# A gated graph cell: the row sums of A's second pair are moved in VectorE's set-up order

### Which function is being tuned?

```python
hidden = emb[items]                                   # 512 x 50 x 128
input_in  = A[:, :, :n] @ (hidden @ w_in.T  + b_in)  + b_iah
input_out = A[:, :, n:] @ (hidden @ w_out.T + b_out) + b_oah
gi = concat([input_in, input_out], 2) @ w_ih.T + b_ih
gh = hidden @ w_hh.T + b_hh
r = sigmoid(i_r + h_r); z = sigmoid(i_i + h_i)        # thirds of gi and gh
n = tanh(i_n + r * h_n)
out = n + z * (hidden - n)
```

### What does the change do?

The three VectorE instructions that sum A's rows for pair 1 and write the sums' high and low parts move from ahead of chunk 0's low parts to behind the bias rows. No instruction is added or removed.

```diff
             last.then_inc(C_split, 1)
-            sum_rows(1, 0, 1)
-            put_hi(1, 1)
-            put_lo(1, 1)
 
             def split_h(c, par):
...
             dve.wait_ge(v_step, 6)
             dve.scalar_tensor_tensor(out=v_rows[:, :], in0=v_hi[:, :].bitcast(fp32), scalar=hi_rows[:, 0:1],
                                      in1=v_mask[:, :], op0=ALU.mult, op1=ALU.add).then_inc(setup_done, 1)
+            sum_rows(1, 0, 1)
+            put_hi(1, 1)
+            put_lo(1, 1)
 
             def step(c, m, j):
```

### Where does the old version spend its time?

One profiled execution on the slowest core, in us unless ns is written; L12 is line 12 of the kernel. 1 busy time (PEld: TensorE's weight loads), 2 busy tenths in 40 slices (PEclk: granted clock), 3 DMA queues, 4 the chain that ended last, 5 costly groups with the idle time before them and its releaser, 6 DMA issues.

```text
span 480.2 us, 11005 instructions
## 1 busy us (share of the span) xinstructions
PE 459.8 (96%) x3415; PEld 427.8 (89%) x3415; DVE 384.9 (80%) x639; ACT 215.6 (45%) x424; POOL 262.6 (55%) x267
## 2 busy tenths in 40 slices
PE   4599999999999999999999999999999999999993
PEld 3389999999999999999999999999999999999992
DVE  5558888888888888988888898888889888888873
ACT  2324455445444544544454444445444544544441
POOL 5777565556556555655555565556556555654000
PEclk9879999999999999999999999999999999999997
DMA  5554455555545556554455554545555554554222
GB/s 102 77 75 74 74 84 85 87 87 79 87 70 79 90 78 88 82 86 73 76 87 83 86 87 79 78 73 87 86 84 82 81 83 71 86 86 65 35 36 34
DMA packets 218289, 37.49 MB, mean 78 GB/s; under 512 B 213538, under 2 KB 215204, under 8 KB 218276
## 3 DMA queue, kind: packets, MB, share of 16 engines
q1 hardware_dynamic: 206640, 23.26, 36.1%
q0 software_dynamic: 8192, 13.15, 13.9%
q10 hardware_dynamic: 3444, 0.93, 0.8%
HBM read 27.85 MB, written 13.11 MB: 85 GB/s over the span
## 4 chain that ended last, share of the span: by engine, by line
PE 93%; SPq 3%; DVE 2%; DMA 1%; issue 0%; ACT 0%; DVEq 0%
PE ps_r L628 22%; PE ps_z L628 22%; PE ps_in L628 17%; PE ps_u L618 10%; PE ps_hn L628 7%; PE ps_h L604 5%; PE ps_r L635 5%; SPq L225 3%; PE ps_z L635 2%; PE ps_in L635 2%; DMA A_sq<-in_r_A_dram 1%; DVE oT L467 0%; DVE rs L433 0%; DVE A_sq L383 0%; DVE u_lo L509 0%
## 5 line engine op out<-in xcount | busy, mean ns | idle before, releaser
L278 POOL DMA_INDIRECT h_nat<-in_L_rec_emb_dram,idx_all x256 | 259.2, 1012 | 177.7 <-PE ps_u L618 101.7
L359 ACT ACTIVATE r_sb<-ps_r 128x400 f32<-128x400 f32 x64 | 32.4, 506 | 167.4 <-PE ps_r L635 167.4
L538 DVE SCALAR_TENSOR_TENSOR t_sb<-ps_hn,bhn_sb,r_sb 128x400 f32<-128x400 f32 x64 | 40.6, 634 | 50.3 <-ACT r_sb L359 48.3
L618 PE MATMUL ps_u<-AT,h_nat 64*128 64x100 f32 x1024 | 74.7, 272 | 0.0
L618 PEld LDWEIGHTS ps_u<-AT,h_nat 64*128 64x128 f32 x1024 | 69.7, 190 | 0.2 <-DVE AT L459 0.2
L509 DVE TENSOR_TENSOR u_lo<-ps_u,u_hi 128x800 fp32r<-128x800 f32 x64 | 62.8, 981 | 0.0
L366 ACT ACTIVATE n_sb<-p_sb 128x400 f32<-128x400 f32 x64 | 34.5, 539 | 43.1 <-DVE p_sb L546 43.1
L337 ACT ACTIVATE u_hi<-ps_u 128x800 fp32r<-128x800 f32 x64 | 53.5, 835 | 0.0
L554 DVE TENSOR_TENSOR e_sb<-d_sb,z_sb 128x400 f32<-128x400 f32 x64 | 37.0, 579 | 18.2 <-ACT z_sb L371 18.2
L628 PE MATMUL ps_in<-u_hi,C_hi 128*128 128x400 f32 x128 | 50.8, 397 | 0.0
L371 ACT ACTIVATE z_sb<-ps_z 128x400 f32<-128x400 f32 x64 | 32.3, 504 | 30.8 <-PE ps_z L628 30.8
(11 more groups left out here) (101 smaller groups left out, 1049.9 us busy)
## 6 DMA issues: line engine op xcount, KB each, us to landing
out_dram<-oT SPq DMA_DIRECT2D x126, 100.0 KB
A_sq<-in_r_A_dram SPq DMA_DIRECT2D x256, 39.1 KB
h_nat<-in_L_rec_emb_dram,idx_all POOLq DMA_INDIRECT x256, 3.1
w_ih_sb<-in_L_rec_w_ih_dram ACTq DMA_DIRECT2D x1, 384.0 KB, 3.5
out_dram<-oT ACTq DMA_DIRECT2D x2, 100.0 KB
w_hh_sb<-in_L_rec_w_hh_dram ACTq DMA_DIRECT2D x1, 192.0 KB, 4.0
items_sb<-in_r_items_dram SPq DMA_DIRECT2D x1, 100.0 KB, 2.5
w_in_sb<-in_L_rec_w_in_dram ACTq DMA_DIRECT2D x1, 64.0 KB, 3.2
```

The source lines that it names most:

```text
L278: pool.indirect_dma_start(out=h_nat[j][:, t, :], out_offset=None, in_=emb, in_offset=bass.IndirectOffsetOnAxis(ap=idx_all[:, at:at + 1], a ...
L359: act.activation(r_sb[par][:, :], ps_r[:, 0:CT], ACT.Sigmoid).then_inc(r_made, 1)
L538: dve.scalar_tensor_tensor(out=t_sb[par][:, :], in0=ps_hn[:, 0:CT], scalar=bhn_sb[:, 0:1], in1=r_sb[par][:, :], op0=ALU.add, op1=ALU.mult) ...
L618: last = pe.matmul(u[:, g], h_nat[j][rows, g, :], A_of, start=True, stop=True)
```

### How fast was the old version?

| what | value |
|---|---|
| time, median of 3 runs | 480.53 us (480.29 to 481.13) |
| the profiled execution: its time, its span | 481.95 us, 480.2 us |
| busy share: TensorE, VectorE, ScalarE, GpSimd | 96%, 80%, 45%, 55% |
| TensorE's share of the chain that ended last | 93% |
| nine matmuls of ps_r in the chain: chunk 0, chunk 1 | 3.37 us, 1.65 us |
| ready by ScalarE for chunk 0: hT_hi, u_hi | 17.28 us, 18.04 us |

### Did it help?

The kernel now needs 0.55% less time.

The kernel took 477.88 us (477.0 to 478.7 in 6 executions) against 480.41 us (479.79 to 481.13 in 6) before: a ratio of 0.9945, 95% interval 0.993 to 0.9959. Timed once more beside an experiment, it took 477.83 us (477.05 to 478.77 in 6) against 481.25 us (479.6 to 483.89 in 15): 0.9917, 0.9892 to 0.9942. The two comparisons put the gain at 2.5 and 3.4 us. The kernel after gave the same both times; the median of the kernel before moved by 0.8 us.

The account below looks back on a forecast made before the run. TensorE was taken to bound the loop. Waits of 2.2 us plus 0.6 to 2.3 us of clock gave 2.8 to 4.5 us, taken as 3.3 us: 477.2 us, range 475.8 to 478.4 us.

Parts of the forecast that it names:

- VectorE's five instructions (low parts and bias rows) fill the idle stretch: Set-up, VectorE idle from 17.44 to 21.2 us: hT_lo, u_lo and bias rows run there, ending near 20.7 us.
- The wait for chunk 1's gathered rows stays, and 2.2 us of waits go: TensorE before chunk 0's gates: the 3.9 us gather wait stays, restart at 21.1 us; waits for hT_lo and v_rows go.
- the two waits: TensorE's waits before chunk 0's gates for hT_lo and v_rows (bias rows), 1.1 us each, both said to go.
- The clock comes back earlier, worth 0.6 to 2.3 us: TensorE unbroken from 21.1 us: full clock earlier than 31 us; each 1 us of work moved there saves 0.5 us.
- its bounds of 24.3 and 27.7 us: Estimated times between which TensorE's clock should rise to 1.0, instead of near 31 us.
- The loop's early chunks might take the head start back: Strongest no-gain case: early chunks wait for gathers or A's loads, 480.5 us; doubted; chance 0.05 of within 0.2%.

### Why was the prediction right?

**The main cause.** The kernel got 2.5 us faster (480.41 to 477.88 us; 3.4 us in a second comparison) because TensorE begins the gates of chunk 0 (its first large matmuls, ps_hn and then ps_r) earlier. VectorE no longer keeps the low parts and the bias rows that they need behind its wait for pair 1 of A. The number that shows it: with VectorE in the new order but TensorE made to wait, in chunk 0 alone, for pair 1's sums and its transposed A, the kernel took 480.96 us, against 477.83 us without those two waits and 481.25 us for the kernel before, all on the same chip.

**"VectorE's five instructions (low parts and bias rows) fill the idle stretch."** Right, with a size off. They were said to end near 20.7 us and ended at 21.59 us in the profile after, since VectorE waited 0.83 and 0.89 us for ScalarE's high parts; in a second profiled execution they ended at 20.94 us. It cost nothing that the traces show: TensorE needed the bias rows at 23.49 us. That one waiting instruction holds up ready ones behind it is what the kernel before shows: the input of chunk 0's hT_lo was there at 17.28 us, and it was made from 22.64 us on. The Trainium skill, "PSUM — Partial Sum Buffer", section "Engine vs sequencer instructions", calls VectorE's queue a strict FIFO; the trace agrees, with those 5.36 us.

**"The wait for chunk 1's gathered rows stays, and 2.2 us of waits go."** Right, but the sum of 2.2 us lacks two terms. TensorE restarted with chunk 1's transposes at 21.43 us (before 21.09), found hT_lo, u_lo and the bias rows made, and began ps_r at 23.49 instead of 25.73 us: 2.24 us. That this equals the two waits is chance: the restart came 0.34 us later, and ps_hn took 0.35 us less without a wait ahead of it (1.36 to 1.01 us). With the later restart went a longer last gather for chunk 1 on GpSimd, 1.40 us, and 1.25 us in the second profiled execution (restart at 21.40 us), where the six other profiled executions, of the kernel before and of the experiments, have 0.99 or 1.00 us; whether VectorE's work in that stretch made it longer was not tried.

**"The clock comes back earlier, worth 0.6 to 2.3 us."** Right, but only just: 0.67 us. The matmuls from 21.43 us on were unbroken, the granted clock rose from 0.50 (1.2 GHz) to 1.0 (2.4 GHz) just past 27 us instead of just past 31 us, and with that the matmuls of ps_u behind chunk 0's ps_r took 0.83 us instead of 1.50. The prediction gives no working for its bounds of 24.3 and 27.7 us. Chunk 0 from ps_r on took 7.68 us instead of 8.71, 1.03 us less, but 0.37 us of that is ps_r, which ran at the low level in both kernels and took 3.00 us instead of 3.37 because it no longer started behind a wait. What the low level costs in this stretch was shown apart from the order: with extra matmuls in the idle stretch of the old order the clock was back by 24.5 us, chunk 0 from ps_r on took 6.26 us, and the kernel 479.04 us against 481.25, though ps_r began only 0.53 us earlier. That the gain is not mostly the clock, the same extra matmuls show in both orders: in the executions whose mean granted clock was 0.994 or more the old order took 478.29 and 478.77 us, the new one 475.73 to 475.77 us.

The Trainium skill, "TensorE: Matmul & The Clock Gate", section "Part 1: The HAM clock gate", says that the same kernel can run a different number of matmuls at the low level from one run to the next. The traces agree: in the two profiled executions of the kernel after, the clock fell at 16.5 to 17.0 us in one and at 20.0 to 20.5 us in the other, and the 16 matmuls of chunk 0's ps_u ahead of the idle stretch took 1.66 us in the one and 1.14 us in the other.

**"The loop's early chunks might take the head start back."** They did not. From chunk 2's transposes to the end the span holds 445.76 us before and 445.73 us after.

**The total.** 477.2 us was predicted and 477.88 us measured. The forecast gain of 3.3 us (2.2 us of waits, 1.1 us of clock) is what the two profiled executions show, 3.27 us, but in part by luck. They hold 2.23 us of waits, 0.67 us of clock, 0.72 us that ps_hn and ps_r took less without a wait ahead of them, which the prediction left out, and 0.34 us lost by the later restart, which it left out too. The medians gave 2.5 and 3.4 us. The 0.7 us between forecast and median is not put down to a term: the median of the kernel before alone moved by 0.8 us between two comparisons. One part of its spread goes with the clock: the shortest of 27 executions took 479.85 us at a mean granted clock of 0.990, the longest 484.02 us at 0.979.

### What carries over to other kernels?

Where an engine runs its instructions in order, look in its timeline for a long idle stretch that ends with a load, and read what stands behind it: what has its inputs already and is needed by the bound engine belongs ahead of the wait. A gain at the start survives to the end only if the bound engine has no slack later; the check is the rest of the span behind the changed stretch, which here was 445.7 us in every version. Price a wait of TensorE with the matmuls that follow it: here each of the two waits cost about 0.35 us beyond its own length, and the matmuls behind the idle stretch ran at the low clock, 0.50, until just past 27 us in the kernel after and just past 31 us in the kernel before.

### What did the runs show of the hardware?

The clock did not only fall in idle time. In one profiled execution of the kernel after it fell between 16.5 and 17.0 us, in a window in which TensorE was busy throughout (0.50 of 0.50 us). TensorE had last stood still for 0.81 us, until 15.89 us, after the float32 matmuls of the bias rows. In the new order with extra matmuls it fell between 17.5 and 18.0 us, though TensorE had been busy for 1.56 us of the 2 us from 14.00 and 1.82 us of the next 2 (a row gives the stretch and its length, the busy time of TensorE's matmuls, its weight loads, VectorE, ScalarE and GpSimd, the granted clock, the DMA share and GB/s):

```profile
14.00:16.00 2.00, 1.56 (x4) 0.29 (x2) 1.90 (x4) 0.40 (x2) 1.68 (x2) 1.00 0.56 84
16.00:18.00 2.00, 1.82 (x21) 1.57 (x22) 1.22 (x4) 1.48 (x5) 1.41 (x2) 0.97 0.49 75
18.00:20.00 2.00, 1.57 (x4) 1.06 (x5) 1.63 (x3) 2.00 (x5) 1.58 (x2) 0.50 0.47 62
```

The Trainium skill, "TensorE: Matmul & The Clock Gate", section "Part 1: The HAM clock gate", puts the fall behind an idle stretch. The kernel before agrees (idle from 17.2 us, fallen by 21.0 us), and so does the second profiled execution of the kernel after (idle from 17.2 us, fallen by 20.5 us). The two executions above do not; why was not tried.

Matmuls of 400 columns, at the low clock, started 0.33 us apart when one followed the other; the first one behind a wait took 0.70 us instead of 0.54, and the next one started 0.50 us after it.
